# Routed rows of a mixture-of-experts layer packed in halves of 64 rows instead of groups of 128

### Which function is being tuned?

```python
route_prob = softmax(xt @ Ws + bs)
p = max(route_prob); routes = argmax(route_prob)
h = gelu(einsum('td,edf->tef', xt, W1) + b1)        # 192 -> 768, nine experts
out = einsum('tef,efd->ted', h, W2) + b2            # 768 -> 192
common = out[:, 0, :]
sel = out of the expert routes[t]
final = where(routes == 0, common * scaling, p * sel + (1 - p) * common)   # scaling = p / stop_gradient(p)
h = h + final
```

### What was edited?

The packing unit is a half of 64 rows with one expert; two halves form a pair of 128 rows, with up to two experts. 43 halves are enough for any routing, which is 22 pairs, the last with one half only. In the up projection each half takes its own weights: the stationary block is 64 columns wide, the moving operand 64 token columns, and the output goes to the upper or lower 64 partitions. The last 64 input rows use 64 x 64 quarters of the array. The down projection has 64 stationary columns, one half after the other. All up weights are loaded once into `W1ALL`; for each pair VectorE copies the first half's up weights to a fixed place and ScalarE the second's. The second half's down weights come by DMA for each pair. VectorE adds the bias with one instruction for each half into `HB`, and ScalarE applies gelu with one instruction for each pair.

```diff
...
-GROUPS = (TOKENS + (EXPERTS - 1) * (P - 1)) // P
+HALF = P // 2
+HALVES = (TOKENS + (EXPERTS - 1) * (HALF - 1)) // HALF
+PAIRS = (HALVES + 1) // 2
+GROUPS = 2 * PAIRS
+EXPERT_HALVES = TOKENS // HALF
...
-        W1 = sb("W1", WCOLS)
         B1T = sb("B1T", EXPERTS * FC)
-        B1R = [sb(f"B1R{i}", FC) for i in range(RING)]
...
-        W1R = [cut(WCOLS) for _ in range(RING)]
-        XTF = [cut(2 * P) for _ in range(RING)]
-        XF = [cut(ROW) for _ in range(RING)]
-        YR = [cut(D) for _ in range(RING)]
-        BASE = [cut(D) for _ in range(4)]
+        W1ALL = cut(EXPERTS * WCOLS)
+        W1 = W1ALL[:, 0:WCOLS]
+        HB = [cut(DFF) for _ in range(2)]
+        HT = [sb(f"HT{i}", DFF) for i in range(2)]
         HTR = HT + [cut(DFF) for _ in range(2)]
+        WUP = [XN2T[:, i * WCOLS:(i + 1) * WCOLS] for i in range(4)]
+        WDOWN = [XN2[:, i * W2_COLS:(i + 1) * W2_COLS] for i in range(2)]
...
-            def load_group_up(n):
-                if n >= RING:
-                    sp.wait_ge(f1_done, 2 * (TILES + n - RING + 1))
-                expert = sp.value_load(GROUP_EXPERT[0:1, n:n + 1], min_val=0, max_val=EXPERTS - 1)
-                load_up(W1R[n % RING], expert, w1_in[n % RING])
-            sp.wait_ge(groups_ready, 1)
-            for n in range(2):
-                load_group_up(n)
+            def load_down_weights(n):
+                if 2 * n + 1 < HALVES:
+                    if n >= 2:
+                        sp.wait_ge(y_done, TILES + 2 * (n - 1))
+                    expert = sp.value_load(GROUP_EXPERT[0:1, 2 * n + 1:2 * n + 2], min_val=0, max_val=EXPERTS - 1)
+                    sp.dma_start(WDOWN[n % 2], w2[:, bass.ds(expert * W2_COLS, W2_COLS)]).then_inc(down_w_in[n % 2], 16)
+            sp.wait_ge(pv_done, FOURS)
+            sp.wait_ge(h_plus_xn, TILES)
+            for r in range(2):
+                sp.wait_ge(v_stored[r], 16 * (TILES // 2))
+            for e in range(1, EXPERTS):
...
+                load_up(e, e + 1, up_w_in)
...
-            def group_up(ns):
-                for n in ns:
-                    pe.wait_ge(w1_in[n % RING], 48 * (n // RING + 1))
-                    pe.wait_ge(ffn_xt, n + 1)
-                    if n == 1:
-                        pe.wait_ge(y_used, TILES)
-                    up_wide(TILES + n, XTF[n % RING], W1R[n % RING], group_banks(n), TILES + n - 2 if n != 1 else None)
-                for n in ns:
-                    up_rest(XTF[n % RING], W1R[n % RING], group_banks(n))
+            def group_up(n):
+                pe.wait_ge(ffn_xt, n + 1)
+                if n == 0:
+                    pe.wait_ge(gelu_done, 2 * TILES)
+                elif n == 1:
+                    pe.wait_ge(y_used, TILES)
+                else:
+                    pe.wait_ge(half_biased, 2 * (n - 1))
+                banks, x = group_banks(n), XTF[n % RING]
+                for h in halves_of(n):
+                    pe.wait_ge(up_w_copied[h], n + 1)
+                    for c in range(FC):
+                        g, at = c // (FC // 2), c % (FC // 2) * P
+                        for b in range(2):
+                            pe.matmul(half(banks, g)[b * HALF:(b + 1) * HALF, at + h * HALF:at + (h + 1) * HALF],
+                                      WUP[n % 2 * 2 + h][:, c * P + b * HALF:c * P + (b + 1) * HALF], x[:, h * HALF:(h + 1) * HALF],
+                                      start=h == 0 and at == 0, stop=False, skip_group_check=True)
+                for h in halves_of(n):
+                    for c in range(FC // 2):
+                        at = c * P
+                        for b in range(2):
+                            for g in range(2):
+                                rows = slice(g * DB, g * DB + DB)
+                                last = pe.matmul(half(banks, g)[b * HALF:(b + 1) * HALF, at + h * HALF:at + (h + 1) * HALF],
+                                                 WUP[n % 2 * 2 + h][rows, DFF + at + b * HALF:DFF + at + (b + 1) * HALF],
+                                                 x[rows, P + h * HALF:P + (h + 1) * HALF],
+                                                 start=False, stop=True, skip_group_check=True)
+                                if c == FC // 2 - 1 and b == 1:
+                                    last.then_inc(half_up_done, 1)
             def group_down(n):
-                expert = pe.value_load(GROUP_EXPERT[0:1, n:n + 1], min_val=0, max_val=EXPERTS - 1)
+                expert = pe.value_load(GROUP_EXPERT[0:1, 2 * n:2 * n + 1], min_val=0, max_val=EXPERTS - 1)
                 if n >= 2:
-                    pe.wait_ge(y_used, TILES + n - 1)
-                down(TILES + n, HTR[n % RING], expert, qk_bank if n % 2 else conv_bank)
-            for n in range(GROUPS):
-                if n + 2 < GROUPS:
+                    pe.wait_ge(y_used, TILES + 2 * (n - 1))
+                pe.wait_ge(pair_gelu_done, n + 1)
+                if 2 * n + 1 < HALVES:
+                    pe.wait_ge(down_w_in[n % 2], 16 * (n // 2 + 1))
+                to = qk_bank if n % 2 else conv_bank
+                for c in range(FC):
+                    for h in halves_of(n):
+                        w = WDOWN[n % 2][:, c * D:(c + 1) * D] if h else W2[:, bass.ds((expert * FC + c) * D, D)]
+                        last = pe.matmul(to[h * HALF:(h + 1) * HALF, 0:D], HTR[n % RING][:, c * P + h * HALF:c * P + (h + 1) * HALF],
+                                         w, start=c == 0, stop=c == FC - 1)
+                        if c == FC - 1:
+                            last.then_inc(y_done, 1)
+            for n in range(PAIRS):
+                if n + 2 < PAIRS:
                     transpose_group(n + 2)
-                group_up((n,))
+                group_up(n)
                 if n >= 1:
                     group_down(n - 1)
-            group_down(GROUPS - 1)
+            group_down(PAIRS - 1)
...
+            def copy_up_weights(n):
+                if 2 * n + 1 < HALVES:
+                    expert = act.value_load(GROUP_EXPERT[0:1, 2 * n + 1:2 * n + 2], min_val=0, max_val=EXPERTS - 1)
+                    if n >= 2:
+                        act.wait_ge(half_up_done, 4 * (n - 1))
+                    act.activation(WUP[n % 2 * 2 + 1], W1ALL[:, bass.ds(expert * WCOLS, WCOLS)], ACT.Copy).then_inc(up_w_copied[1], 1)
+            act.wait_ge(groups_ready, 1)
+            act.wait_ge(up_w_in, 48 * (EXPERTS - 1))
             for n in range(2):
                 copy_group(n)
-            for n in range(GROUPS):
-                if n + 2 < GROUPS:
+                copy_up_weights(n)
+            for n in range(PAIRS):
+                if n + 2 < PAIRS:
                     copy_group(n + 2)
-                act.wait_ge(b1_copied, n + 1)
-                gelu(TILES + n, HTR[n % RING], B1R[n % RING], score_banks if n % 2 else up_banks,
-                     TILES + n - RING if n >= RING else (TILES - 1 if n < 2 else None))
+                act.wait_ge(half_biased, min(2 * n + 2, HALVES))
+                if n >= RING:
+                    act.wait_ge(y_done, TILES + 2 * (n - RING + 1))
+                elif n < 2:
+                    act.wait_ge(y_done, TILES)
+                act.activation(HTR[n % RING][:, 0:DFF], HB[n % 2][:, 0:DFF], ACT.Gelu).then_inc(pair_gelu_done, 1)
+                if n + 2 < PAIRS:
+                    copy_up_weights(n + 2)
...
+            def dve_expert(n, h):
+                return dve.value_load(GROUP_EXPERT[0:1, 2 * n + h:2 * n + h + 1], min_val=0, max_val=EXPERTS - 1)
+            def halves_of(n):
+                return range(2 if 2 * n + 1 < HALVES else 1)
+            def copy_up_weights(n):
+                expert = dve_expert(n, 0)
+                if n >= 2:
+                    dve.wait_ge(half_up_done, 4 * (n - 1))
+                dve.tensor_copy(WUP[n % 2 * 2], W1ALL[:, bass.ds(expert * WCOLS, WCOLS)]).then_inc(up_w_copied[0], 1)
+            def add_b1(n):
+                for h in halves_of(n):
+                    expert = dve_expert(n, h)
+                    dve.wait_ge(half_up_done, min(4 * n + 4, 2 * HALVES))
+                    if n >= 2 and h == 0:
+                        dve.wait_ge(pair_gelu_done, n - 1)
+                    banks = (score_banks if n % 2 else up_banks)[:, :].rearrange("p (g w) -> p g w", g=2)[:, :, 0:FH]
+                    shape = [P, 2, FC // 2, HALF]
+                    bias = B1T[:, bass.ds(expert * FC, FC)].rearrange("p (g c) -> p g c", g=2)
+                    dve.tensor_tensor(HB[n % 2].rearrange("p (g c k) -> p g c k", g=2, k=P)[:, :, :, h * HALF:(h + 1) * HALF],
+                                      banks.rearrange("p g (c k) -> p g c k", k=P)[:, :, :, h * HALF:(h + 1) * HALF],
+                                      bias.unsqueeze(3).to_broadcast(shape), ALU.add).then_inc(half_biased, 1)
             def add_group(n):
-                expert = dve.value_load(GROUP_EXPERT[0:1, n:n + 1], min_val=0, max_val=EXPERTS - 1)
```

(150 more changed lines are left out.)

### Where does the old version spend its time?

One profiled execution on the slowest core, in us unless ns is written; L12 is line 12 of the kernel. 1 busy time (PEld: TensorE's weight loads), 2 busy tenths in 40 slices (PEclk: granted clock), 3 DMA queues, 4 the chain that ended last, 5 costly groups with the idle time before them and its releaser, 6 DMA issues.

```text
span 372.7 us, 9462 instructions
## 1 busy us (share of the span) xinstructions
PE 352.5 (95%) x3275; PEld 324.1 (87%) x3275; DVE 171.8 (46%) x517; ACT 160.5 (43%) x507; POOL 175.0 (47%) x234
## 2 busy tenths in 40 slices
PE   4899999999999999998889999999999999999992
PEld 3788788989999899988879899999999999999991
DVE  3466778888888864554423664112111111111111
ACT  1022232333333356666653633355555555555530
POOL 1567797977776765343111057500333333333333
PEclk9999999999999999999999999999999999999998
DMA  8835475899655311101000047654765766666310
GB/s 262 255 118 145 138 213 181 253 210 293 191 171 173 126 48 49 41 11 35 0 2 2 1 117 249 191 101 146 183 167 148 189 165 161 164 169 171 78 17 0
DMA packets 39591, 49.70 MB, mean 133 GB/s; under 512 B 9788, under 2 KB 31305, under 8 KB 39545
## 3 DMA queue, kind: packets, MB, share of 16 engines
q1 hardware_dynamic: 34521, 43.39, 38.9%
q0 software_dynamic: 5024, 5.72, 9.0%
HBM read 39.84 MB, written 10.27 MB: 134 GB/s over the span
## 4 chain that ended last, share of the span: by engine, by line
PE 87%; ACT 3%; DVE 3%; DMA 2%; SPq 2%; issue 1%; POOL 1%; POOLq 0%; DVEq 0%
PE up_banks L589 11%; PE conv_bank L476 9%; PE score_banks L606 7%; PE up_banks L597 7%; PE qk_bank L606 7%; PE conv_bank L606 7%; PE score_banks L539 7%; PE score_banks L589 4%; PE vo_bank L555 4%; PE score_banks L597 3%; PE turn_bank L481 2%; PE qk_bank L517 2%; PE qk_bank L518 2%; PE turn_bank L499 2%; PE conv_bank L567 1%; PE vo_bank L524 1%
## 5 line engine op out<-in xcount | busy, mean ns | idle before, releaser
L1234 POOL DMA_INDIRECT out<-ARENA,SLOT_ROWS x25 | 38.6, 1545 | 90.2 <-DVE ARENA L1133 69.0
L476 PE MATMUL conv_bank<-ARENA 128*128 128x192 f32 x216 | 42.7, 352 | 7.3 <-DMA ARENA<-in_conv_w 5.5
L778 ACT ACTIVATE HT<-up_banks,B1T 128x128 f32<-128x128 f32 x108 | 29.8, 375 | 37.9 <-PE up_banks L597 37.9
L476 PEld LDWEIGHTS conv_bank<-ARENA 128*128 128x128 f32 x216 | 38.3, 206 | 8.4 <-DMA ARENA<-in_conv_w 5.5
L1186 POOL TENSOR_TENSOR ARENA<-ARENA,R 108x768 f32<-108x768 f32 x16 | 23.9, 1495 | 38.5 <-DVE R L908 38.4
L589 PE MATMUL up_banks<-XN2T,W 128*128 128x128 f32 x216 | 27.3, 276 | 3.0 <-DVE QK L954 3.0
L589 PEld LDWEIGHTS up_banks<-XN2T,W 128*128 128x128 f32 x216 | 26.1, 192 | 3.9 <-DVE QK L954 3.9
L606 PE MATMUL score_banks<-W,HT 128*128 128x192 f32 x156 | 28.6, 333 | 0.3 <-issue 0.3
L1174 POOL TENSOR_TENSOR ARENA<-QK,GM 128x432 f32<-128x432 f32 x32 | 28.8, 922 | 0.0
L1224 POOL DMA_INDIRECT packed_tokens<-XN,SLOT x18 | 17.9, 992 | 21.9 <-DVE SLOT L1037 16.8
L539 PEld LDWEIGHTS score_banks<-QK,ARENA 48*108 48x108 f32 x512 | 25.7, 172 | 2.1 <-issue 2.1
(11 more groups left out here) (168 smaller groups left out, 791.0 us busy)
## 6 DMA issues: line engine op xcount, KB each, us to landing
ARENA<-in_w SPq DMA_DIRECT2D x25, 384.0 KB
ARENA<-in_patches SPq DMA_DIRECT2D x18, 384.0 KB, 3.7
ARENA<-v_rows SPq DMA_DIRECT2D x48, 108.0 KB
W<-in_w SPq DMA_DIRECT2D x9, 576.0 KB, 5.8
ARENA<-in_w_rest SPq DMA_DIRECT2D x50, 96.0 KB
packed_tokens<-ZERO POOLq DMA_DIRECT2D x1, 2425.0 KB, 16.5
ARENA<-packed_tokens SPq DMA_DIRECT2D x25, 97.0 KB, 2.9
v_rows<-ARENA SPq DMA_DIRECT2D x18, 96.0 KB, 1.7
```

The costliest lines, as they stand in the source:

```text
L476: last = pe.matmul(conv_bank[:, 0:D], PT[t % 2][:, c * P:c * P + P], CW[:, c * D:c * D + D], start=c == 0, stop=c == KC - 1)
L778: last = act.activation(h[:, to:to + P], half(banks, g)[:, c * P:c * P + P], ACT.Gelu, bias=b1[:, bias:bias + 1])
L1234: pool.indirect_dma_start(out, bass.IndirectOffsetOnAxis(ap=SLOT_ROWS[:, 2 * n + 1:2 * n + 2].bitcast(I32), axis=0), YR[n % RING], None, b ...
```

### What were the times without the change?

| What | Value |
|---|---|
| Median of 3 runs | 374.35 us (373.47 to 376.22) |
| Time of the profiled execution | 374.54 us |
| Its span | 372.7 us |
| TensorE matmul busy | 352.5 us, 95% |
| TensorE weight load busy | 324.1 us, 87% |
| VectorE / ScalarE / GpSimd busy | 46% / 43% / 47% |
| TensorE share of the chain that ended last | 87% |
| Granted TensorE clock, 0 to 360 us | 1.00 |

### Did it help?

Change in run time: +2.7%.

The changed kernel takes 384.33 us (383.0 to 388.57, 4 runs) where the kernel before, beside it, takes 374.98: a ratio of 1.027, 95% interval 1.018 to 1.036. It is slower clear of the noise, whether by more than 2% is not settled. Medians here are of all runs, ratios of the fast ones alone.

The account below looks back on a forecast made before the run. From 250 us on TensorE alone was taken to bound the kernel: 21.5 pairs at 6.1 us, 131 us against 114 for 25 groups, plus 2 us at the start: 374 + 17 + 2 = 393 us, range 377 to 408.

Parts of the forecast that it names:

- The question is how well neighbouring halves of the array overlap: Up projection on TensorE: each part 1.41 us by a 29 ns floor, 2.06 by 56 ns passes plus 30 ns changes.
- Down 2.3 us: Down projection on TensorE: 12 x (179 + 15 ns, half a change of tile), about 2.3 us a pair.
- Transposes 0.21 us: Transposes on TensorE: 0.21 us in a group before the change; included in the forecast for a pair.
- The sum, 6.1 us a pair: TensorE's routed-row work: 5.3 to 6.6 us a pair, taken as 6.1, nearer the upper end; 131 us in all.
- VectorE may bind at 5.9 us a pair: VectorE's weight copy, bias adds, adds and scaling, five expert reads: up to 5.9 us a pair; may bind if array doesn't.
- 2 us at the start: Start of the routed rows: 2 us added for the first copies.
- DMA off the path: DMA of the three fewer groups, like ScalarE near 4 us a pair, was held to be off the path.
- The way to the other side, 367 us by a pair of 4.95: Array quarters all side by side, down 2.15 us, passes at most 27 ns: 367 us; faster by over 1% given 0.07.

### Why was the prediction right and its reasons were not?

The time, 384.3 us, lies in the predicted range of 377 to 408 and on the predicted side, though 9 us under the 393 that was named. The account behind it was wrong in its main term: it laid the loss to the array, and on the array the change wins. That the time fell into the range is luck in good part: the array was put 28 us too high (1.3 us in each of 21.5 pairs), and terms that the sum left out or put too low made up for 19 of them.

**The main cause.** Each pair's down projection first reads its expert number into a register of TensorE. The kernel before does this too, behind row halves that take 72 ns a pass, and there it costs nothing. Behind the new 64 x 64 quarter matmuls of 18 ns a pass it is laid bare: 0.44 to 0.53 us of idle TensorE in nearly every pair, and down 0.07 longer. With the read moved behind the wide part of the up projection, or ahead of the transposes, the gap is gone. In a kernel whose first weight copies and row loads had been moved earlier, the late read alone took 377.73 us against 369.24 with the read between the parts of the up projection (medians). The stage of the routed rows, from the first up matmul to the end of the last down projection on the chain that ended last, took 114.0 us against 103.0, or 104.5 with the read ahead of the transposes. It is 111.7 us in the kernel before: the packing saves 7 to 9 us of it, and the late read costs 10 to 11. The two earlier moves don't flatter this comparison, since the kernel before has no wait of TensorE from 250 us on that they could take away.

**The ledger, from one profiled execution of each kernel** (spans of 372.7 and 383.2 us, 10.5 more): packing -8.7 and the bare read +11.0, both by the stage of 103.0 us; the stage starts later, +3.1 (TensorE waited 2.83 us for the first weights' copy and 0.51 for packed rows, and had come there 0.2 earlier); half clock after that pause +2.6 (the first pair's up and the next transposes took 4.94 us where they take 2.78 with the weights in time, and the next wide part 2.03 instead of 1.55); +2.0, which is what is left of the stage (118.6 - 103.0 - 11.0 - 2.6) and of which 1.6 are waits for packed rows; the tail behind the last matmul +0.5. The term for the start is the least firm: the kernel after was granted a clock of 0.50 from 16 to 18 us in its profile and the kernel before 1.00, and of two mended kernels one with such a dip began the stage at 253.12 us and one without at 251.36.

**Step by step:**

- *"The question is how well neighbouring halves of the array overlap", 1.41 to 2.06 us for each part of up.* Right for the wide part, 1.55 us. Wrong for the quarters, 0.86 us, under the floor: that floor was 29 ns a pass from column halves in attention, and the quarters take 18 ns. One difference in the code is that quarters take turns between the row halves too, while blocks of the wide part share all rows; no run changed that alone. The Trainium skill, TensorE: Matmul & The Clock Gate, section "The mechanism", says that a weight load overlaps matmuls in flight only where the row group differs; the rows are in line with it, 32 ns a pass in the wide part and 18 in the quarters.
- *Down 2.3 us:* 2.10 without the late read, less than the 2.15 of the full array. The two column halves with 192 moving columns run side by side, starts 0.01 us apart.
- *Transposes 0.21 us:* 0.37, since the first of them now takes 0.26. It comes behind column halves where it came behind full-array matmuls. The Trainium skill, TensorEngine Tiling (Array Packing), section "Key Properties", says that changing the tiling mode drains TensorE; the row agrees with it, at 0.15 us, but no run here changed the mode alone. The kernel before shows the same 0.26 in the one place where a transpose follows its row halves:

```profile
253.26 0.87 PE up_banks L597 x12
254.13 0.26 PE vo_bank L481
```

- *The sum, 6.1 us a pair:* 5.39. The array was put 1.3 us too high (0.24 wide, 0.93 quarters, 0.13 down), while 0.44 for the read and 0.15 for the transposes were not in the sum. The step that failed is the list of terms: the reads of an expert number were counted on VectorE, five a pair, and never on TensorE, whose own read stood in the diff.
- *VectorE may bind at 5.9 us a pair:* it didn't. Its copy of 1,152 columns takes 0.76 us, not 1.3: the rate of 0.95 ns a column had been drawn between an add that reads PSUM and a small copy within SBUF, two kinds of operation. With the start, the rows and the read mended VectorE is busy for about 12 of 20 us.
- *2 us at the start:* it was 3.1, and the clock was left out, 2.6 more.
- *DMA off the path:* not quite. The queue orders the rows' load behind a wait for the down weights' buffer. In the changed kernel TensorE's waits for rows are 2.1 us in all. Once the read and the start were mended, loading rows one pair earlier took 3.4 us off the stage (107.8 to 104.5), and the median went from 374.38 to 369.34.
- *The way to the other side, 367 us by a pair of 4.95:* this is nearly where the kernel with read, start and rows mended stands, 4.88 us and 369.3. Not by its working, though: it allowed 27 ns a pass for both parts of up, and the wide part takes 32, the quarters 18.

The runs show that the read's place decides, not the waits, nor the order of matmuls, which stayed the same. One more row speaks against the waits and against the change to column halves: where the early read happened to follow quarters with no down projection between, in the second pair, TensorE stood idle for 0.54 us ahead of a transpose, and with the read between the parts of up this was gone. That the sequencer has gained a lead on the array behind slow passes (12 of 72 ns, 48 of 32 ns, 24 of 88 ns) and has none behind 48 of 18 ns is the reading that fits all five placements (the kernel before, behind down, between the parts of up, ahead of down, and behind the quarters ahead of a transpose); the lead itself is seen in no row.

### What carries over to other kernels?

Where matmuls are cut smaller, list what else TensorE's own instruction stream holds, above all register reads and dynamic addresses: here the read was free behind passes of 32 ns and more and cost about half a microsecond behind passes of 18 ns. Put such a read behind the longest matmuls, well ahead of its use. Look, too, at the first block of a new stage by itself, because a pause there can be paid again in clock, as it was here, and at loads queued behind waits for another buffer, whose slack shrinks as the array gets faster.

### What did the runs show of the hardware?

- A read of one number into a TensorE register costs 0.44 to 0.54 us when laid bare (0.54 where no wait of the down projection stands beside it), and in a steady pair nothing behind 48 passes of 32 ns (the wide part) or behind the 24 passes of the down projection.
- 64 x 64 quarter matmuls of float32 with 64 moving columns run at 18 ns a pass; 128 x 64 ones at 32 ns, and the down projection's 24 column-half passes of 192 moving columns take 2.10 us, where 12 full-array passes with the same columns take 2.15.
- A pause of 2.8 us was followed by some 6 us at half clock; the same matmuls without the pause stayed at full clock.
- A first transpose took 0.26 us behind row halves, column halves or quarters, and 0.11 behind full-array matmuls.
- A copy of 128 x 1,152 float32 within SBUF takes 0.76 us on VectorE and 1.15 us on ScalarE, while a VectorE operation of 128 x 192 that reads PSUM takes 0.36.
